# A decoder layer's first output stage: the residual on GpSimd, the norm on ScalarE, and a deeper order over eight groups

## Chip, cores and metric

The kernel runs on one core of a Trainium2 chip. The time is the device time of one launch in microseconds (us), the median of several runs. The profile is that of one execution. The engines are TensorE (PE; PEld is its weight load), VectorE (DVE), ScalarE (ACT), GpSimd (POOL) and SyncE (SP), which issues the DMAs.

## The reference

One decoder layer with a layer norm behind each of three parts: a recurrent time mix, a cross attention over a context of 1444 rows, and a mixture of eight experts. x is 32 batches x 100 steps x 128 channels, the context 32 x 1444 x 128, all in fp32. The change lies between the recurrence and the cross attention:

```python
# time mix, after the recurrence over 100 steps (wkv: batch, step, head, 8)
mean = jnp.mean(wkv, axis=(1, 3), keepdims=True)       # per batch and head
var = jnp.mean(jnp.square(wkv - mean), axis=(1, 3), keepdims=True)
wkv_n = ((wkv - mean) / jnp.sqrt(var + 1e-05)).reshape(Bx, Tx, Cx)
wkv_n = wkv_n * gn_weight + gn_bias
out = (wkv_n @ W_o.T + b_o) * g                        # g = silu(x_g @ W_g.T + b_g)
# around it
x = _layernorm(x + out)
q = x @ Wq + bq                                        # first step of the cross attention
x = _layernorm(x + softmax(q k^T / sqrt(8)) v @ Wo + bo)
x = _layernorm(x + experts(x))
```

## The kernel before

The program has four stages: the input projections; the recurrence on VectorE, beside which TensorE and ScalarE project keys and values of all batches and SyncE stores them; the output stage of the time mix; then attention over 32 batches and the experts over eight groups of four batches. Each engine has one in-order queue, which is the order of the code of its block; semaphores join them. Nothing is reordered by a scheduler, so the order of the loops is the order of the work.

The output stage is what changes. `wkv` has batch and head group on the partitions, step by step in the free dimension. VectorE makes its statistics (L1261, L1264), ScalarE the root (L887), VectorE the reciprocal (L1269), normalises in four instructions, one for each head (L1272), and turns it into `wkvT`, channels on the partitions (L1275). Then come NG = 8 groups of G = 4 batches, GT = 400 columns each:

- `output_projection`, TensorE L559, `wog` x `wkvT`, into PSUM bank 0 or 1;
- `gated`, VectorE L1282: adds the bias, multiplies by the gate `gT`, into `og`. `gT` lies step first (t, b), as the projections made it, so a group's 400 values are read with a stride;
- `residual`, TensorE L569 and L570: for each batch, `og` and x, each as a matmul with the identity, summed in PSUM bank 2 or 3; this also turns the result to steps on the partitions;
- `x1_stats`, VectorE L1291 and L1294; `x1_std`, ScalarE L899; `x1_norm`, VectorE L1303 and L1305 (four instructions), into `x1`;
- `q_projection`, TensorE: four transposes of `x1` (L578) into bank 4 or 5, ScalarE's copy `x1T_copy` (L894), the projection (L583) into bank 6 or 7, ScalarE's `q_copy` (L904) into `qT`;
- `q_max`, VectorE L1312, the largest |q| of each batch.

The loops run one group ahead: TensorE does the projection of group g+1, the residual of g, then all of `q_projection` of g-1, in which it waits for ScalarE's copy in the middle. Two buffers of each kind alternate.

After the groups VectorE sets two tiles (L1328, L1329), takes a bound from the keys of batch 0 (L1337, L1340) and spreads q over the heads (L1344, `spread_q`). TensorE starts the attention's scores (L601) when the maxima, the sets and the spread are done; ScalarE takes exponentials (L923) of PSUM banks 0 to 6, and TensorE multiplies them with the values (L615).

## Time and profile before

| what | us |
|---|---|
| median of 3 runs | 1186.55 (1186.33 to 1186.76) |
| the profiled execution | 1186.35 |
| its span in the trace | 1184.6 |
| TensorE busy | 1113.3 (94%) |
| ScalarE busy | 878.2 (74%) |
| VectorE busy | 593.4 (50%) |
| GpSimd busy | 102.0 (9%) |

The span holds the instructions; the 1.75 us around it belong to the launch. Busy shares are means over stages with different limits, so the tables by window and the timeline say more than these shares. A group of instructions is named by its line in the kernel. "x4" counts instructions, and a number in brackets is the idle time of that engine just before, with what ended it.

### The profile page before, as it was taken

Reading aid. Unit: us, or ns where it says so; the run is one execution under the profiler, and the core shown is the slowest. Engines: PE = TensorE matmul, PEld = TensorE weight load, DVE = VectorE, ACT = ScalarE, POOL = GpSimd, SP = SyncE. Lnnn points to the kernel's source line nnn. Section 1 sums busy time; section 2 is a strip of 40 time slices with the busy share of each in tenths; the row PEclk is TensorE's granted clock in tenths of the full one; section 3 lists DMA queues with packets and bytes.
Section 4 is the critical chain, followed back from the end, with each engine's and each line's share of the span. In section 5 each row is a group of like instructions: output and inputs, shape, how many; then the busy total and the mean of one; then the engine's idle time right before and its main releaser. Section 6 shows DMA issues by size and latency. Waiting matters only on the chain.

```text
span 1184.6 us, 30580 instructions
## 1 busy us (share of the span) xinstructions
PE 1113.3 (94%) x11511; PEld 575.8 (49%) x11511; DVE 593.4 (50%) x1861; ACT 878.2 (74%) x1333; POOL 102.0 (9%) x157
## 2 busy tenths in 40 slices
PE   7879999938799999999999999999999996999997
PEld 3547666627444444444444444444444442777775
DVE  7999999997512213122131221312213122688886
ACT  4657665631489899899898989989999895555654
POOL 2242455520000000000000000000000000000000
PEclk9999999979899999999999999999999998899999
DMA  4578999940212213122131221212222110000000
GB/s 157 182 274 313 411 392 390 359 167 1 55 57 86 81 59 106 55 84 80 59 106 55 85 79 61 103 55 87 77 63 101 55 55 2 1 15 7 7 14 15
DMA packets 32174, 130.58 MB, mean 110 GB/s; under 512 B 4369, under 2 KB 11517, under 8 KB 32125
## 3 DMA queue, kind: packets, MB, share of 16 engines
q1 hardware_dynamic: 32124, 129.98, 30.9%
q8 instruction: 24, 0.39, 0.1%
q14 instruction: 26, 0.21, 0.1%
HBM read 76.36 MB, written 53.61 MB: 110 GB/s over the span
## 4 chain that ended last, share of the span: by engine, by line
PE 74%; DVE 21%; issue 3%; ACT 1%; DMA 0%; DVEq 0%; POOL 0%; SPq 0%; ACTq 0%
PE ps L601 30%; PE ps L615 26%; PE ps L753 5%; DVE ps L1214 4%; PE ps L741 4%; PE ps L746 4%; DVE ps L1207 3%; DVE arena L1205 3%; DVE arena L1195 3%; PE ps L597 1%; DVE arena L1208 1%; DVE arena L1065 1%; PE ps L570 1%; PE ps L734 1%; DVE arena L1093 1%
## 5 line engine op out<-in xcount | busy, mean ns | idle before, releaser
L923 ACT ACTIVATE arena<-ps 128x400 f32<-128x400 f32 (+4 forms) x864 | 610.2, 761 | 70.0 <-PE ps L601 41.1
L601 PE MATMUL ps<-arena 32*128 32x400 f32 (+1 forms) x3072 | 383.1, 545 | 4.9 <-DVE arena L1344 4.9
L615 PE MATMUL ps<-arena 128*18 128x200 f32 x6144 | 335.8, 336 | 0.2 <-ACT arena L923 0.2
L615 PEld LDWEIGHTS ps<-arena 128*18 128x18 f32 x6144 | 142.1, 96 | 261.7 <-issue 115.1
L1348 DVE COPY arena<-ps 128x400 f32<-128x400 f32 x32 | 18.4, 574 | 381.2 <-PE ps L615 381.2
L601 PEld LDWEIGHTS ps<-arena 32*128 32x128 f32 (+1 forms) x3072 | 127.1, 177 | 135.0 <-ACT arena L923 102.5
L515 PEld LDWEIGHTS ps<-wv_s,arena 128*128 128x128 f32 (+1 forms) x768 | 90.0, 190 | 24.6 <-DMA arena<-ctxT_dram 11.9
L515 PE MATMUL ps<-wv_s,arena 128*128 128x128 f32 (+1 forms) x768 | 98.3, 282 | 3.7 <-DMA arena<-ctxT_dram 3.7
L520 PE MATMUL ps<-arena,wk_s 128*128 128x482 f32 (+1 forms) x192 | 85.1, 578 | 0.0
L1020 POOL TENSOR_TENSOR arena<-arena 128x256 f32<-128x256 f32 x100 | 72.7, 727 | 129.2 <-DVE arena L1205 128.5
L1551 DVE SCALAR_TENSOR_TENSOR arena<-ps,arena 100x128 f32<-100x128 f32 x256 | 71.7, 342 | 23.0 <-PE ps L753 21.0
L753 PEld LDWEIGHTS ps<-arena 128*100 128x100 f32 x512 | 62.6, 167 | 17.8 <-issue 9.5
L1364 DVE TENSOR_TENSOR xo<-ps,x_all 100x128 f32 (+1 forms) x32 | 9.3, 291 | 121.6 <-PE ps L597 121.6
L958 ACT ACTIVATE arena<-ps,arena 128x400 f32<-128x400 f32 x64 | 37.8, 590 | 40.4 <-PE ps L741 39.3
L753 PE MATMUL ps<-arena 128*100 128x128 f32 x512 | 65.5, 273 | 0.0
L746 PE MATMUL ps<-arena 128*128 128x400 f32 x128 | 55.5, 515 | 0.1
L741 PE MATMUL ps<-arena 128*128 128x400 f32 x128 | 55.2, 524 | 0.0
L839 ACT ACTIVATE arena<-ps 128x512 f32<-128x512 f32 (+1 forms) x66 | 34.8, 562 | 26.1 <-PE ps L515 20.2
L1337 DVE TENSOR_REDUCE kabs<-arena 128x1 f32<-128x1444 f32 x32 | 52.7, 1647 | 0.2 <-DMA arena<-k_d 0.2
L846 ACT ACTIVATE arena<-ps,vecc 128x482 f32<-128x482 f32 (+1 forms) x66 | 43.3, 662 | 11.7 <-PE ps L520 5.7
L520 PEld LDWEIGHTS ps<-arena,wk_s 128*128 128x128 f32 x192 | 34.5, 189 | 35.6 <-issue 32.5
L964 ACT ACTIVATE arena<-ps,arena 128x400 f32<-128x400 f32 x64 | 37.9, 593 | 18.6 <-PE ps L746 16.0
(162 smaller groups left out, 940.4 us busy)
## 6 DMA issues: line engine op xcount, KB each, us to landing
arena<-v_d SPq DMA_DIRECT2D x30, 864.0 KB, 4.5
arena<-ctxT_dram SPq DMA_DIRECT2D x32, 722.0 KB, 8.6
arena<-k_d SPq DMA_DIRECT2D x30, 722.0 KB, 4.1
v_d<-arena SPq DMA_DIRECT2D x22, 864.0 KB, 9.9
k_d<-arena SPq DMA_DIRECT2D x22, 722.0 KB, 11.4
v_d<-x_all SPq DMA_DIRECT2D x10, 864.0 KB, 11.7
k_d<-x_all SPq DMA_DIRECT2D x10, 722.0 KB, 12.5
out_dram<-arena SPq DMA_DIRECT2D x8, 200.0 KB
```

The source lines that it names most:

```text
L515: last = nc.tensor.matmul(ps[0:m, i, t % 4 * C:(t % 4 + 1) * C], ctx_s[u][:, t * 128:t * 128 + m], wv_s[:], start=True, stop=True)
L520: nc.tensor.matmul(ps[:, 3 + i, 0:KC[i]], wk_s[:], ctx_s[u][:, o:o + KC[i]], start=True, stop=True).then_inc(kv_posted, 1)
L601: return nc.tensor.matmul(ps[0:m, bank, 0:4 * T], kT[u][lo:lo + 32, t * 128:t * 128 + m], qbd[u][lo:lo + 32, :, :], start=True, stop=True)
L615: last = nc.tensor.matmul(ps[32 * j:32 * j + 2 * VW, ACC, un * 200:un * 200 + 200], vst[u][0:m, t, c:c + 2 * VW], pexp[t % 3][0:m, o:o + 200],
L741: nc.tensor.matmul(ps[:, 2 + e % 2, 0:GT], wexp[0][:, e, :], x2T[u][:, :], start=True, stop=True).then_inc(h1_posted, 1)
L746: nc.tensor.matmul(ps[:, 4 + e % 2, 0:GT], wexp[1][:, e, :], h1[e % 2][:, :], start=True, stop=True).then_inc(h2_posted, 1)
L753: last = nc.tensor.matmul(ps[0:T, 6 + e % 2, b * C:(b + 1) * C], h2[e % 2][:, b * T:(b + 1) * T], wexp[2][:, e, :], start=True, stop=True)
L923: nc.scalar.activation(pexp[t % 3][0:m, 4 * T * lo:4 * T * hi].rearrange("p (a n) -> p a n", a=hi - lo), ps[0:m, bank:bank + hi - lo, 0:4 ...
L1020: nc.gpsimd.tensor_tensor(rprod.rearrange("p (h i j) -> p h i j", h=4, i=D), state[t % 2].rearrange("p (h i j) -> p h i j", h=4, i=D), rkv ...
L1214: V.tensor_reduce(err, p[:, :, :, :], AX.X, ALU.add).then_inc(recur, 1)
L1337: V.tensor_reduce(kabs[:, u:u + 1], kT[u][:, :], AX.X, ALU.max, apply_absolute_value=True).then_inc(chain, 1)
L1551: last = V.scalar_tensor_tensor(x2[u][:, b, :], ps[0:T, 6 + e % 2, b * C:(b + 1) * C], cw[u][:, b, e:e + 1], x2[u][:, b, :], ALU.mult, ALU ...
```

## The change

Eight edits, all in or beside the output stage:

1. A second copy of x, batch first, comes as the input `xT_b`; SyncE loads it over `xTt` (as `xb`) once all input projections are done.
2. GpSimd adds it to `og` in place. TensorE's residual of eight matmuls a group becomes four plain transposes of `og` (`tokens_first`).
3. ScalarE writes the gate batch first, so that `gated` reads 400 neighbours.
4. The layer norm's four normalising instructions move from VectorE to ScalarE, as scale and shift; VectorE makes the shift (`x1_shift`).
5. The three loops run deeper: in turn k TensorE does the transposes of x1 of group k-3, the projection of k, the turn of k-1, and the q projection of k-3; ScalarE and VectorE likewise from k to k-4.
6. `q_projection` uses one PSUM bank, 6, so that bank 7 is free.
7. The group norm is split at step 52: VectorE normalises and turns the first 52 steps, ScalarE normalises the other 48, which VectorE then turns.
8. The two sets and batch 0's `spread_q` move into the last full turn of VectorE's loop; TensorE no longer waits for the maxima, and waits for the last q copy only before the second tile of scores.

```diff
@@ -102,6 +102,7 @@
+GN_CUT = 52
 BANKS = 7
@@ -225,6 +226,7 @@
         xTt = view(carve((T + 1) * B), (T + 1) * B)
+        xb = xTt[:, 0:B * T]
         over_ctx = at[0]
@@ -439,6 +446,9 @@
+            sp.wait_ge(proj_done, NUN + NCK)
+            sp.dma_start(xb, xT_b).then_inc(xb_in, 16)
+
             def load_k(b, u):
@@ -559,39 +569,39 @@
-            def residual(g, u):
-                pe.wait_ge(og_ready, g + 1)
+            def tokens_first(g, u):
+                pe.wait_ge(summed, g + 1)
                 if g >= 2:
                     pe.wait_ge(x1_ready, g - 1)
-                xb = xTt.rearrange("p (t b) -> p b t", b=B)
                 for b in range(G):
-                    o = ps[0:T, 2 + u, b * C:(b + 1) * C]
-                    nc.tensor.matmul(o, og[u][:, b * T:(b + 1) * T], ident[:], start=True, stop=False)
-                    last = nc.tensor.matmul(o, xb[:, g * G + b, 1:T + 1], ident[:], start=False, stop=True)
+                    last = nc.tensor.transpose(ps[0:T, 2 + u, b * C:(b + 1) * C], og[u][:, b * T:(b + 1) * T], ident[:])
                 last.then_inc(x1p_posted, 1)
...
-            def q_projection(g, u):
+            def channels_first(g, u):
                 pe.wait_ge(x1_ready, g + 1)
...
                 last.then_inc(x1T_posted, 1)
+
+            def q_projection(g, u):
                 pe.wait_ge(x1T_ready, g + 1)
-                if g >= 2:
-                    pe.wait_ge(q_ready, g - 1)
-                nc.tensor.matmul(ps[:, 6 + u, 0:GT], wq_s[:], x1T[u][:, :], start=True, stop=True).then_inc(q_posted, 1)
+                if g:
+                    pe.wait_ge(q_ready, g)
+                nc.tensor.matmul(ps[:, 6, 0:GT], wq_s[:], x1T[u][:, :], start=True, stop=True).then_inc(q_posted, 1)
...
             pe.wait_ge(wog_ready, 1)
-            pe.wait_ge(wkv_ready, 1)
-            output_projection(0, 0)
-            for g in range(NG):
-                if g + 1 < NG:
-                    output_projection(g + 1, (g + 1) % 2)
-                residual(g, g % 2)
-                if g:
-                    q_projection(g - 1, (g - 1) % 2)
-            q_projection(NG - 1, 1)
+            pe.wait_ge(wkv_ready, 2)
+            for k in range(NG + 3):
+                if k >= 3:
+                    channels_first(k - 3, (k - 3) % 2)
+                if k < NG:
+                    output_projection(k, k % 2)
+                if 1 <= k <= NG:
+                    tokens_first(k - 1, (k - 1) % 2)
+                if k >= 3:
+                    q_projection(k - 3, (k - 3) % 2)
@@ -651,6 +661,8 @@
                 for t in range(KT):
+                    if first and t == 1:
+                        pe.wait_ge(q_ready, NG)
                     for g in range(4):
@@ -664,7 +676,6 @@
-            pe.wait_ge(qabs_ready, NG)
             pe.wait_ge(acc_cleared, 2)
@@ -787,7 +798,8 @@
                         act.wait_ge(kk_done, NSP)
-                    nc.scalar.activation(gT[:, 32 * t0:32 * (t0 + n)], src, ACT.Silu, bias=vecc[:, 5:6]
+                    nc.scalar.activation(gT.rearrange("p (b t) -> p t b", b=B)[:, t0:t0 + n, :],
+                                         src.rearrange("p (t b) -> p t b", b=B), ACT.Silu, bias=vecc[:, 5:6]
                                          ).then_inc(evacuated, 1)
@@ -886,6 +898,11 @@
                                  ACT.Sqrt, bias=eps_s[:]).then_inc(std_ready, 1)
+            act.wait_ge(gn_shift, 1)
+            for h in range(4):
+                w = wkv[:, GN_CUT + 1:T + 1, 8 * h:8 * h + 8]
+                last = nc.scalar.activation(w, w, ACT.Identity, scale=small[:, 84 + h:85 + h], bias=small[:, 88 + h:89 + h])
+            last.then_inc(gn_done, 1)
@@ -899,19 +916,32 @@
-            def q_copy(g, u):
+            def x1_norm(g, u):
+                act.wait_ge(shift_ready, g + 1)
+                if g == 0:
+                    act.wait_ge(v_out[NB3 - 1], 16 * len(range(NB3 - 1, B - KEEP, NB3)))
+                    act.wait_ge(k_out[NB3 - 1], 16 * len(range(NB3 - 1, B - KEEP, NB3)))
+                o = 32 * u
+                for b in range(G):
+                    last = nc.scalar.activation(x1[:, g * G + b, :], ps[0:T, 2 + u, b * C:(b + 1) * C], ACT.Identity,
+                                                scale=bst[0:T, o + 12 + b:o + 13 + b],
+                                                bias=bst[0:T, o + 16 + b:o + 17 + b])
+                last.then_inc(x1_ready, 1)
+
+            def q_copy(g):
                 act.wait_ge(q_posted, g + 1)
-                nc.scalar.activation(qT[:, g * GT:(g + 1) * GT], ps[:, 6 + u, 0:GT], ACT.Identity, bias=vecc[:, 0:1]
+                nc.scalar.activation(qT[:, g * GT:(g + 1) * GT], ps[:, 6, 0:GT], ACT.Identity, bias=vecc[:, 0:1]
                                      ).then_inc(q_ready, 1)
...
-            for g in range(NG):
-                if g:
-                    x1T_copy(g - 1, (g - 1) % 2)
-                x1_std(g)
-                if g:
-                    q_copy(g - 1, (g - 1) % 2)
-            x1T_copy(NG - 1, 1)
-            q_copy(NG - 1, 1)
+            for k in range(NG + 4):
+                if k >= 4:
+                    q_copy(k - 4)
+                if 2 <= k < NG + 2:
+                    x1_std(k - 2)
+                if 3 <= k < NG + 3:
+                    x1T_copy(k - 3, (k - 3) % 2)
+                if 2 <= k < NG + 2:
+                    x1_norm(k - 2, k % 2)
@@ -1026,6 +1056,12 @@
                         scale_r((t + 2) // 4)
+
+            pool.wait_ge(xb_in, 16)
+            for g in range(NG):
+                pool.wait_ge(og_ready, g + 1)
+                nc.gpsimd.tensor_tensor(og[g % 2][:, :], og[g % 2][:, :], xb[:, g * GT:(g + 1) * GT], ALU.add
+                                        ).then_inc(summed, 1)
@@ -1267,21 +1303,24 @@
             link(V.reciprocal(small[:, 84:88], small[:, 80:84]))
+            means = small[:, 64:72].rearrange("p (h n) -> p h n", n=2)[:, :, 0]
+            V.scalar_tensor_tensor(small[:, 88:92], means, -1.0, small[:, 84:88], ALU.mult, ALU.mult).then_inc(gn_shift, 1)
             for h in range(4):
-                w = wkv[:, 1:T + 1, 8 * h:8 * h + 8]
+                w = wkv[:, 1:GN_CUT + 1, 8 * h:8 * h + 8]
                 last = V.tensor_scalar(w, w, small[:, 64 + 2 * h:65 + 2 * h], small[:, 84 + h:85 + h],
...
             link(last)
-            V.transpose(wkvT.rearrange("p (b t) -> p t b", b=B), wkv[:, 1:T + 1, :]).then_inc(wkv_ready, 1)
+            turned_wkv = wkvT.rearrange("p (b t) -> p t b", b=B)
+            V.transpose(turned_wkv[:, 0:GN_CUT, :], wkv[:, 1:GN_CUT + 1, :]).then_inc(wkv_ready, 1)
+            dve.wait_ge(gn_done, 1)
+            V.transpose(turned_wkv[:, GN_CUT:T, :], wkv[:, GN_CUT + 1:T + 1, :]).then_inc(wkv_ready, 1)
             base2 = n_pre + n[0]
...
                     dve.wait_ge(x1p_posted, g - 1)
-                V.scalar_tensor_tensor(og[u].rearrange("p (b t) -> p b t", b=G),
-                                       ps[:, u, 0:GT].rearrange("p (b t) -> p b t", b=G), bo2[:],
-                                       gT.rearrange("p (t b) -> p b t", b=B)[:, g * G:(g + 1) * G, :],
+                V.scalar_tensor_tensor(og[u][:, :], ps[:, u, 0:GT], bo2[:], gT[:, g * GT:(g + 1) * GT],
                                        ALU.add, ALU.mult).then_inc(og_ready, 1)
@@ -1294,18 +1333,12 @@
-            def x1_norm(link, g, u):
-                if g == 0:
-                    dve.wait_ge(v_out[NB3 - 1], 16 * len(range(NB3 - 1, B - KEEP, NB3)))
-                    dve.wait_ge(k_out[NB3 - 1], 16 * len(range(NB3 - 1, B - KEEP, NB3)))
+            def x1_shift(link, g, u):
                 dve.wait_ge(std_ready, g + 2)
...
                 link(V.reciprocal(bst[0:T, o + 12:o + 16], bst[0:T, o + 8:o + 12]))
-                for b in range(G):
-                    last = V.tensor_scalar(x1[:, g * G + b, :], ps[0:T, 2 + u, b * C:(b + 1) * C],
-                                           bst[0:T, o + 2 * b:o + 2 * b + 1], bst[0:T, o + 12 + b:o + 13 + b],
-                                           ALU.subtract, ALU.mult)
-                last.then_inc(x1_ready, 1)
+                V.scalar_tensor_tensor(bst[0:T, o + 16:o + 20], bst[0:T, o:o + 8].rearrange("p (b n) -> p b n", n=2)[:, :, 0],
+                                       -1.0, bst[0:T, o + 12:o + 16], ALU.mult, ALU.mult).then_inc(shift_ready, 1)
@@ -1313,20 +1346,24 @@
             link, n = chained(dve, chain, base2)
-            gated(0, 0)
-            for g in range(NG):
-                if g + 1 < NG:
-                    gated(g + 1, (g + 1) % 2)
-                x1_stats(link, g, g % 2)
-                if g >= 2:
-                    q_max(g - 2)
-                x1_norm(link, g, g % 2)
-            q_max(NG - 2)
-            q_max(NG - 1)
+            def spread_q(b, u):
+                return V.tensor_tensor(qbd[u][:, :, :], qT[:, bass.ds(b * T, T)].unsqueeze(1).broadcast_to([C, Q4, T]),
+                                       headmask[:].unsqueeze(2).broadcast_to([C, Q4, T]), ALU.mult)
+
+            for k in range(NG + 4):
+                if 2 <= k < NG + 2:
+                    x1_shift(link, k - 2, k % 2)
+                if k >= 4:
+                    q_max(k - 4)
+                if k < NG:
+                    gated(k, k % 2)
+                if 1 <= k <= NG:
+                    x1_stats(link, k - 1, (k - 1) % 2)
+                if k == NG:
+                    V.memset(acc_s[:, :, :], 1.0).then_inc(acc_cleared, 1)
+                    V.memset(ps[:, ACC, :], 0.0).then_inc(acc_cleared, 1)
+                    spread_q(0, 0).then_inc(qbd_ready, 1)
             base2 += n[0]
-
-            V.memset(acc_s[:, :, :], 1.0).then_inc(acc_cleared, 1)
-            V.memset(ps[:, ACC, :], 0.0).then_inc(acc_cleared, 1)
             dve.wait_ge(acc_cleared, 2)
@@ -1339,10 +1376,6 @@
                                 ).then_inc(kbound_ready, 1)
-
-            def spread_q(b, u):
-                return V.tensor_tensor(qbd[u][:, :, :], qT[:, bass.ds(b * T, T)].unsqueeze(1).broadcast_to([C, Q4, T]),
-                                       headmask[:].unsqueeze(2).broadcast_to([C, Q4, T]), ALU.mult)
@@ -1389,7 +1422,6 @@
             score_bound(0, 0, base2)
-            spread_q(0, 0).then_inc(qbd_ready, 1)
             base2 += 1
```

Where instructions stand now. First TensorE's queue in the middle of the groups; L569 and L570 are the two halves of the residual, L578 the transposes of x1, L583 the q projection, L559 the output projection. Before:

```order
L578 MATMUL ps<-ident,x_all 128x100 [waits x1_ready]
L578 MATMUL ps<-ident,x_all 128x100 x3
L583 MATMUL ps<-arena,wq_s 128x400 [waits x1T_ready]
L559 MATMUL ps<-arena,wog 128x400 [waits og_ready]
L569 MATMUL ps<-ident,arena 100x128 [waits x1_ready,og_ready]
L570 MATMUL ps<-ident,arena 100x128
L569 MATMUL ps<-ident,arena 100x128
L570 MATMUL ps<-ident,arena 100x128
L569 MATMUL ps<-ident,arena 100x128
L570 MATMUL ps<-ident,arena 100x128
L569 MATMUL ps<-ident,arena 100x128
L570 MATMUL ps<-ident,arena 100x128
```

Now, with L585 the transposes of x1, L569 the output projection, L577 the transposes of the sum and L592 the q projection:

```order
L585 MATMUL ps<-ident,x_all 128x100 [waits x1T_ready,x1_ready]
L585 MATMUL ps<-ident,x_all 128x100 x3
L569 MATMUL ps<-arena,wog 128x400 [waits og_ready]
L577 MATMUL ps<-ident,arena 100x128 [waits x1_ready,summed]
L577 MATMUL ps<-ident,arena 100x128 x3
L592 MATMUL ps<-arena,wq_s 128x400 [waits q_ready,x1T_ready]
```

The eight residual matmuls became four transposes that wait for GpSimd's sum, and the q projection stands two pieces behind the transposes whose copy it needs.

VectorE's queue for one middle group, before (L1303 reciprocal, L1305 normalising, L1282 gating, L1291 and L1294 statistics, L1312 maximum):

```order
L1303 RECIPROCAL arena<-arena 100x4 [waits std_ready]
L1305 TENSOR_SCALAR x_all<-ps,arena 100x128 [waits chain]
L1305 TENSOR_SCALAR x_all<-ps,arena 100x128 x3
L1282 SCALAR_TENSOR_TENSOR arena<-ps,bo,xo 128x400 [waits x1p_posted,o_posted]
L1291 BN_STATS arena<-ps 100x6 [waits x1p_posted]
L1291 BN_STATS arena<-ps 100x6 x3
L1294 BN_AGGR arena<-arena 100x2 [waits chain]
L1294 BN_AGGR arena<-arena 100x2 x3
L1312 TENSOR_REDUCE qabs<-arena 128x4 [waits q_ready]
```

Now (L1339 reciprocal, L1340 shift, L1345 maximum, L1323 gating, L1330 and L1333 statistics):

```order
L1339 RECIPROCAL arena<-arena 100x4 [waits std_ready]
L1340 SCALAR_TENSOR_TENSOR arena<-arena 100x4 [waits chain]
L1345 TENSOR_REDUCE qabs<-arena 128x4 [waits q_ready]
L1323 SCALAR_TENSOR_TENSOR arena<-ps,bo,xo 128x400 [waits x1p_posted,o_posted]
L1330 BN_STATS arena<-ps 100x6 [waits x1p_posted]
L1330 BN_STATS arena<-ps 100x6 x3
L1333 BN_AGGR arena<-arena 100x2 [waits chain]
L1333 BN_AGGR arena<-arena 100x2 x3
L1339 RECIPROCAL arena<-arena 100x4 [waits std_ready]
```

The four normalising instructions have left, and each reciprocal, which waits for ScalarE's root, stands right behind the statistics that the root is made of.

The end of VectorE's groups, before (L1328 and L1329 sets, L1337 and L1340 the bound, L1344 the spread):

```order
L1303 RECIPROCAL arena<-arena 100x4 [waits std_ready]
L1305 TENSOR_SCALAR x_all<-ps,arena 100x128 [waits chain]
L1305 TENSOR_SCALAR x_all<-ps,arena 100x128 x3
L1312 TENSOR_REDUCE qabs<-arena 128x4 [waits q_ready] x2
L1328 MEMSET arena 128x512
L1329 MEMSET ps 128x512
L1337 TENSOR_REDUCE kabs<-arena 128x1 [waits kv_copied,acc_cleared]
L1340 TENSOR_TENSOR kbound<-kabs,qabs 128x1 [waits chain]
L1344 TENSOR_TENSOR arena<-arena,headmask 128x400
```

Now (L1363 and L1364 sets, L1350 the spread):

```order
L1363 MEMSET arena 128x512
L1364 MEMSET ps 128x512
L1350 TENSOR_TENSOR arena<-arena,headmask 128x400
L1339 RECIPROCAL arena<-arena 100x4 [waits std_ready]
L1340 SCALAR_TENSOR_TENSOR arena<-arena 100x4 [waits chain]
L1345 TENSOR_REDUCE qabs<-arena 128x4 [waits q_ready] x3
L1374 TENSOR_REDUCE kabs<-arena 128x1 [waits kv_copied,acc_cleared]
L1377 TENSOR_TENSOR kbound<-kabs,qabs 128x1 [waits chain]
```

Sets and spread stand ahead of the last group's reciprocal, the bound behind everything.

## Rows read from the trace of the kernel before

**Rows 1.** Windows: engines busy by stage; columns PE, PEld, DVE, ACT, POOL, clock, DMA share, GB/s.
```profile
283.00:316.00 33.00, 23.09 (x130) 17.53 (x129) 25.61 (x88) 10.26 (x20) 0.00 (x0) 0.91 0.07 20
316.00:990.00 674.00, 673.95 (x9210) 275.15 (x9214) 154.57 (x341) 607.12 (x861) 0.00 (x0) 1.00 0.22 74
```

**Rows 2.** Timeline, group norm: start us, us, engine, line, operation, [idle before, releaser].
```profile
258.75 2.52 DVE L1272 TENSOR_SCALAR arena<-arena 128x800 f32<-128x800 f32 x4
261.30 5.80 DVE L1275 STREAM_TRANSPOSE arena<-arena 128x3200 f32<-128x3200 f32 x1
...
267.25 3.01 PE L559 MATMUL ps<-arena,wog 128*128 128x400 f32 x4 [19.68 <-DVE arena L1275]
```

**Rows 3.** Timeline, one group from reciprocal to reciprocal, all engines but those left out.
```profile
288.15 0.17 DVE L1303 RECIPROCAL arena<-arena 100x4 f32<-100x4 f32 x1
...
288.36 1.37 DVE L1305 TENSOR_SCALAR x_all<-ps,arena 100x128 f32<-100x128 f32 x4
...
289.64 0.88 DVE L1282 SCALAR_TENSOR_TENSOR arena<-ps,bo,xo 128x400 f32<-128x400 f32 x1
...
291.28 0.89 DVE L1291 BATCH_NORM_STATS2 arena<-ps 100x6 f32<-100x128 f32 x4 [0.77 <-PE ps L570]
291.63 0.50 ACT L894 ACTIVATE arena<-ps 128x400 f32<-128x400 f32 x1 [2.68 <-PE ps L578]
...
292.18 0.94 PE L583 MATMUL ps<-arena,wq_s 128*128 128x400 f32 x2 [0.59 <-ACT arena L894]
...
292.50 0.54 DVE L1312 TENSOR_REDUCE qabs<-arena 128x4 f32<-128x400 f32 x1
292.62 0.30 ACT L899 ACTIVATE arena<-arena,eps_s 100x4 f32<-100x4 f32 x1 [0.49 <-DVE arena L1294]
...
292.96 0.17 DVE L1303 RECIPROCAL arena<-arena 100x4 f32<-100x4 f32 x1
```

**Rows 4.** Groups by form of the stage, 266 to 316 us: count, busy, mean ns.
```profile
L570 PE MATMUL ps<-ident,arena 128*100 128x128 f32 x64 | 16.4, 340 | 0.0
...
L904 ACT ACTIVATE arena<-ps,vecc 128x400 f32<-128x400 f32 x8 | 4.7, 592 | 3.0 <-PE ps L583 3.0
...
L578 PE MATMUL ps<-ident,x_all 100*128 100x100 f32 x32 | 4.2, 252 | 2.0 <-DVE x_all L1305 2.0
```

**Rows 5.** Timeline, from the last projection to the attention.
```profile
309.48 1.49 PE L583 MATMUL ps<-arena,wq_s 128*128 128x400 f32 x2 [0.59 <-ACT arena L894]
...
311.62 1.28 ACT L923 ACT_TABLE_LOAD   x1
...
312.25 0.48 DVE L1328 MEMSET arena<- 128x512 f32 x1
...
315.13 0.57 DVE L1344 TENSOR_TENSOR arena<-arena,headmask 128x400 f32<-128x400 f32 x1
...
315.85 4.84 PE L601 MATMUL ps<-arena 32*128 32x400 f32 x24 [4.88 <-DVE arena L1344]
...
317.55 4.55 ACT L923 ACTIVATE arena<-ps 128x400 f32<-128x400 f32 x7 [4.65 <-PE ps L601]
...
320.62 0.88 PE L615 MATMUL ps<-arena 128*18 128x200 f32 x16
```

**Rows 6.** Groups by form of the whole trace, ScalarE and GpSimd.
```profile
L1020 POOL TENSOR_TENSOR arena<-arena 128x256 f32<-128x256 f32 x100 | 72.7, 727 | 129.2 <-DVE arena L1205 128.5 <-DVE arena L1195 0.8
...
L795 ACT ACTIVATE arena<-ps,vecc 128x128 f32<-128x128 f32 x3 | 1.1, 367 | 0.0
```

**Rows 7.** Windows of one microsecond; the clock is the third number from the right.
```profile
272.00:273.00 1.00, 1.00 (x8) 1.00 (x8) 0.00 (x0) 0.00 (x0) 0.00 (x0) 0.91 0.00 0
...
309.00:310.00 1.00, 0.52 (x1) 0.30 (x2) 0.00 (x0) 0.43 (x1) 0.00 (x0) 0.87 0.00 0
```

**Rows 8.** Windows before the recurrence ends.
```profile
240.00:245.00 5.00, 5.00 (x31) 3.61 (x30) 5.00 (x17) 3.62 (x7) 2.54 (x4) 1.00 0.20 84
245.00:250.00 5.00, 2.57 (x10) 1.29 (x8) 5.00 (x18) 3.49 (x6) 1.82 (x3) 1.00 0.27 111
```

8 lines of the change are left out of this document (7 added, 1 removed).

## The prediction

> **What bounds the kernel now.** I read the stage table first, because the change touches one stage only. From 316.0 us on TensorE is busy 673.95 of 674.00 us; in the 33 us before it nobody is: TensorE 23.09, VectorE 25.61, ScalarE 10.26 [rows 1]. So that stretch is a chain of hand-overs, and shortening it moves everything behind it forward. The timeline says where it begins and ends. VectorE's normalisation and turn end when TensorE starts its first output projection at 267.25 [rows 2]. ScalarE's first exponential of the attention runs at 317.55 [rows 5]. Between them lie 50.3 us: eight groups and a tail. In one group [rows 3] the reciprocal stands at 288.15 and again at 292.96, so a group costs 4.81 us: 38.5 of the 50.3. In it the reader should see that VectorE's statistics waited 0.77 us for TensorE's second residual matmul, and ScalarE's copy 2.68 us for TensorE's transposes: TensorE's queue is the pace, with 64 instructions each for the two residual halves, of which 340 ns is the mean of one, beside 32 for the 32 transposes [rows 4].
>
> **The group norm, split.** Before, four VectorE instructions over 800 elements (2.52 us from 258.75) and a turn of 5.80 us [rows 2] follow each other: 8.5 us to 267.25. Now VectorE takes 52 of 100 steps: 2.52 x 0.52 = 1.3 us, a tiny instruction of about 0.2 ahead of them for ScalarE's shift, then turns of 3.0 and 2.8 us. ScalarE's 48 steps are four instructions over 384 elements. The row nearest is 592 ns for 400 elements with one per-partition operand [rows 4]; with a second one I take 680, so 2.7 us from about 259.0, done at 261.7, 1.6 us before the first turn ends at 263.4. Covered. If ScalarE took over 4.3 us, the second turn would wait. Sum 1.3 + 0.2 + 5.8 + 0.2 for hand-overs = 7.5: TensorE starts at 266.3, **-1.0 us**.
>
> **The group loop.** Removed from TensorE: 16 instructions a group with the identity (two passes for each of 8 matmuls); added: 4 transposes. L578 does such transposes, 4 a group. VectorE loses the four normalising instructions (1.37 us a group) and gains a tiny one (0.2). Its gating read gT with a stride, 0.88 us; now it reads in a row. The bounds are 0.57, which VectorE's spread of q takes for the same 128x400 from memory [rows 5], and 0.88, if the stride cost nothing [rows 3]; the new instruction has the spread's form of access but one operand more, in PSUM, so I take **0.70**. GpSimd gets the add: 727 ns for 256 elements [rows 6], so 400 give 1.14 us. ScalarE gets four normalising instructions over 128 elements with two per-partition operands. One such with one operand has 367 ns [rows 6]; with a second I take 0.45 and, since neighbours overlap by about 0.1, 1.5 us for four. Bounds 1.1 (no price for the second operand) and 2.4 (0.6 each, none overlapping).
>
> The code's order says who waits. VectorE now goes: scale and shift of group k-2, maximum of k-4, gating of k, statistics of k-1, and the next scale waits for ScalarE's root of those statistics. So one turn of VectorE's ring is reciprocal and shift 0.33 + maximum 0.46 (292.50 to 292.96) + gating 0.62 + statistics 1.22 (291.28 to 292.50) + 0.12 to ScalarE's root + 0.30 + 0.04 back [rows 3] = **3.09 us**. TensorE's ring at full clock is two projections at 0.75, two sets of transposes at 0.42: 2.3. ScalarE's is 0.5 + 0.2 + 0.4 + 1.5 = 2.6 plus hand-overs. GpSimd 1.14. So VectorE with one ScalarE round trip sets the pace. ScalarE has the least room: its normalising must end 0.3 to 0.4 us before the next statistics do, or the root comes late.
>
> The first group pays its chain in full. TensorE starts at 1.2 GHz as before, when the clock rose only some 5 us after the first projection (0.91 in the microsecond 272 to 273 [rows 7]): projection 1.6, gating 0.7, add 1.1, transposes 0.7, statistics 1.3, root 0.3, scale and shift 0.4, normalising 1.5, transposes 0.5, copy 0.5, projection 0.94, copy 0.59: 10.1, with eleven hand-overs of 0.05 and half a microsecond behind group 1's work **11.2 us**. Then seven turns of 3.09 = 21.6. At k=8 the two memsets and group 0's spread (0.48 + 0.50 + 0.57 = 1.55) stand ahead of the last scale; the turns without gating and the unhurried last maximum give as much back. The last projection of before ran at the low clock, 1.49 us against 0.94 (the clock fell in 309 to 310, in a drain where TensorE worked 0.52 of that microsecond [rows 7]); the new drain is thinner still, so I add 0.7. Sum 11.2 + 21.6 + 0.7 = 33.5 us, against 311.60 - 267.25 = 44.35: **-10.8 us**.
>
> **The tail.** Before, after the last q copy (ends 311.60) come a maximum, two memsets, a bound's reduction of 1.66 and the spread, then TensorE at 315.85, and the exponential 5.95 us after the copy [rows 5]. Now memsets and spread are done, and TensorE's first four scores stand right behind its last projection. ScalarE goes from the copy to its table load of 1.28 us, and at 1.31 us after the copy the scores have long been there, even at the low clock (24 instructions in 4.84 us, so eight in 1.6 us [rows 5]): **-4.6 us**. The first product with the values began 3.07 us after the first exponential, since its scores were late; now it waits for three exponentials and the scores of the third tile, about 2.4: **-0.6 us**. From there TensorE is full as before.
>
> **Costed at nothing.** SyncE's load of the second copy of x (128 x 3200 x 4 B = 1.6 MB) stands behind the last key store and ahead of the kept stores; the DMA engines are busy only 0.20 between 240 and 245 and 0.27 in the five us after [rows 8], and the first add comes at about 269. Without that gap it would only push the kept stores, and nothing before the experts' load waits for those. The seven SiLU writes of ScalarE go to memory with a stride now; TensorE worked 2.57 of the five us from 245 and then sat idle [rows 8] until 267.25 [rows 2], while VectorE was still in the recurrence, so some microseconds of delay to that queue are covered; uncovered, each would cost itself. The wait for the stores moves from VectorE to ScalarE; they have ended long before.
>
> **Sum.** -1.0 - 10.8 - 4.6 - 0.6 = -17.0. The profiled execution took 1186.35 us, 1184.6 of it in the span; the median of the three runs, 1186.55, is 0.2 above. Forecast **1169.4 us**; its own range, from the bounds of gating (-0.6, +1.1) and normalising (-0.9, +1.0) and the start of the attention, is 1167.3 to 1171.3.
>
> **Rivals.**
> (a) *TensorE's clock falls in the middle.* Before, TensorE worked 23.09 of 33 us [rows 1]; now it would 2.3 of 3.09, about the same share, but of that only 1.5 is projections, the rest transposes. For: the clock did fall in the drain, where only one projection and one set of transposes were left to a group [rows 5, 7]. Against: there it waited for a whole round of the other engines, and the new gaps are under 0.5 us each. At 1.2 GHz a group costs TensorE 2 x 1.4 + 2 x 0.6 = 4.0 us, 0.9 more than VectorE's ring. From the third group on it costs 2.6, through all eight 5.0: 1172.0, at worst 1174.4. The Trainium skill speaks for this rival: "TensorE: Matmul & The Clock Gate", Part 4: PE-mode transpose, says that a transpose does not count as work for the clock. By that rule half of the new loop's TensorE time would not hold the clock up and the time would be that of this rival; no row here separates it, since the residual's matmuls were never taken away.
> (b) *The change doesn't do what it says at the gating*: reading in a row is no cheaper than 0.88. The ring is 3.27: +1.1, 1170.5.
> (c) *ScalarE becomes the bound.* If an instruction with two per-partition operands costs 0.6 and doesn't overlap, its ring is 0.5 + 0.2 + 0.4 + 2.4 and hand-overs, 3.8: +0.7 x 7 = 4.9, 1174.3. For: two operands have no row. Against: one operand added only some 90 ns (592 against 500, where the copy of the same size has none [rows 3, 4]). For the second operand only a page has a price: the Trainium skill, "ScalarE: Activation LUTs", What ACT_TABLE_LOAD costs, gives 93 ns for each such operand; by it four take about 1.6, and the sum would be 1169.5.
> (d) *Slower than before: GpSimd becomes the bound.* Every group now passes through one add on GpSimd, and eight in a row cannot overlap. If one took T, the stage would be 2.4 to the first, 8T, and some 10 us from the last to the first exponential; that is as long as before at T = 4.9 us, and slower beyond. Its rows say 2.84 ns an element, so T = 1.1; it would need four times that, for instance if GpSimd were locked out while VectorE works. In the recurrence it ran at 727 ns beside a busy VectorE. At T = 6: 1195.
>
> **How the numbers follow.** Forecast with its range 0.52, (a) 0.27, (b) 0.10, (c) 0.07, (d) 0.02, and 0.02 for a gain that is lost at the attention's start. (a), (b) and (c) all lie within 1166.5 to 1174.8. 0.2% (2.4 us) is about what a measurement of this kernel can tell from no change: only (d) and part of the last case are not faster by that.
>
> **What would show it.** Right: TensorE's first output projection at 266.3; GpSimd's adds 1.1 us each; statistics every 3.1 us with VectorE's reciprocal waiting for ScalarE's root; the table load straight behind the last q copy at about 299.7 and the first exponential near 301. Wrong: a granted clock of 0.50 between 275 and 290, ScalarE's root waiting behind the normalising, gaps on VectorE before the statistics that GpSimd or TensorE ends, or a longer attention.

## The result, and the profile after

| | before | after |
|---|---|---|
| median, us | 1186.65 (1186.33 to 1188.21, 4 runs) | 1174.61 (1173.35 to 1175.36, 4 runs) |
| the profiled execution | 1186.35 | 1174.53 |
| its span | 1184.6 | 1172.7 |
| TensorE's first output projection | 267.25 | 266.63 |
| one group, reciprocal to reciprocal | 4.81 | 2.97 |
| first exponential | 317.55 | 300.77 |
| first product with the values | 320.62 | 303.65 |
| VectorE's copy of batch 0's sums | 341.00 | 324.04 |
| of batch 1's, of batch 31's | 362.14, 994.40 | 346.33, 982.73 |

The ratio is 0.9895 (95% interval 0.9878 to 0.9912): faster by 1.05%. The forecast was 1169.4, its wide range 1166.5 to 1174.8: the time lies 0.2 us under the upper end of the wide range, and outside the forecast's own range, 1167.3 to 1171.3. The table says where to look. As far as batch 0's sums the kernel is 16.96 us ahead, as forecast (17.0). Behind batch 1 (batches are counted from 0 to 31) it is 15.81 ahead and stays so to batch 30; behind batch 31 it is 11.67. So 1.15 and 4.13 us, 5.3 together, are lost in two places inside the attention, which the change doesn't touch.

The stage itself first. The timeline of the kernel after, the group norm (columns as in [rows 2], which these answer to):

```profile
258.94 1.71 DVE L1310 TENSOR_SCALAR arena<-arena 128x416 f32<-128x416 f32 x4
259.06 2.50 ACT L904 ACTIVATE arena<-arena 128x384 f32<-128x384 f32 x4 [0.44 <-DVE arena L1307]
260.68 3.11 DVE L1314 STREAM_TRANSPOSE arena<-arena 128x1664 f32<-128x1664 f32 x1
263.64 2.85 DVE L1316 STREAM_TRANSPOSE arena<-arena 128x1536 f32<-128x1536 f32 x1
```

ScalarE's part ends at 261.56, two microseconds before VectorE needs it. One group of the loop, answering to [rows 3], all engines:

```profile
284.14 0.18 DVE L1339 RECIPROCAL arena<-arena 100x4 f32<-100x4 f32 x1 [0.37 <-ACT arena L916]
284.23 0.60 PE L577 MATMUL ps<-ident,arena 128*100 128x128 f32 x4
284.35 0.16 DVE L1340 SCALAR_TENSOR_TENSOR arena<-arena 100x4 f32<-100x4 f32 x1
284.43 0.56 DVE L1345 TENSOR_REDUCE qabs<-arena 128x4 f32<-128x400 f32 x1
284.55 1.51 ACT L926 ACTIVATE x_all<-ps,arena 100x128 f32<-100x128 f32 x4
284.66 0.84 PE L592 MATMUL ps<-arena,wq_s 128*128 128x400 f32 x2
284.91 0.62 DVE L1323 SCALAR_TENSOR_TENSOR arena<-ps,bo,xo 128x400 f32<-128x400 f32 x1
285.45 0.88 DVE L1330 BATCH_NORM_STATS2 arena<-ps 100x6 f32<-100x128 f32 x4
285.61 1.04 POOL L1063 TENSOR_TENSOR arena<-arena 128x400 f32<-128x400 f32 x1 [1.94 <-DVE arena L1323]
285.93 0.61 ACT L933 ACTIVATE arena<-ps,vecc 128x400 f32<-128x400 f32 x1
286.11 0.56 PE L585 MATMUL ps<-ident,x_all 100*128 100x100 f32 x4 [0.61 <-ACT x_all L926]
286.37 0.38 DVE L1333 BATCH_NORM_AGGREGATE arena<-arena 100x2 f32<-100x6 f32 x4
286.51 0.86 PE L569 MATMUL ps<-arena,wog 128*128 128x400 f32 x2
286.78 0.30 ACT L916 ACTIVATE arena<-arena,eps_s 100x4 f32<-100x4 f32 x1 [0.24 <-DVE arena L1333]
286.98 0.48 ACT L911 ACTIVATE arena<-ps 128x400 f32<-128x400 f32 x1
287.11 0.18 DVE L1339 RECIPROCAL arena<-arena 100x4 f32<-100x4 f32 x1 [0.36 <-ACT arena L916]
```

VectorE works without a gap from one reciprocal to the end of the statistics and then waits 0.36 for ScalarE's root. TensorE waits 0.61 for ScalarE's normalising and no engine's idle time here ends on TensorE. ScalarE has 0.24 us of idle time left in 2.97: it is nearly the bound as well. The end of the stage, answering to [rows 5]:

```profile
297.13 1.70 PE L592 MATMUL ps<-arena,wq_s 128*128 128x400 f32 x2 [0.59 <-ACT arena L911]
298.76 4.96 PE L611 MATMUL ps<-arena 32*128 32x400 f32 x24
298.87 0.59 ACT L933 ACTIVATE arena<-ps,vecc 128x400 f32<-128x400 f32 x1 [1.79 <-PE ps L592]
299.48 1.28 ACT L953 ACT_TABLE_LOAD   x1
300.77 4.55 ACT L953 ACTIVATE arena<-ps 128x400 f32<-128x400 f32 x7
303.65 0.88 PE L625 MATMUL ps<-arena 128*18 128x200 f32 x16
```

Then the two losses. TensorE alone, where its loop over pairs of batches begins, and behind the loop:

```profile
342.73 1.04 PE L611 MATMUL ps<-arena 32*128 32x400 f32 x8 [0.73 <-issue]
...
977.42 0.52 PE L625 MATMUL ps<-arena 36*18 36x200 f32 x6 [0.23 <-ACT arena L953]
980.88 1.49 PE L625 MATMUL ps<-arena 36*18 36x200 f32 x10 [2.94 <-issue]
```

"issue" means that the engine waited for nothing that the profile shows. It stood in the middle of eight matmuls of the same kind (an fp32 matmul is two passes, so x6 and x10 are three and five of them), whose data lay ready. The only transfer there is this one (DMA queues, 976 to 980 us; packets, MB, share):

```profile
q8 instruction: 1, 0.02, 1.7%
```

It is a piece of some engine's program; the view doesn't say whose. It was on its way at 978.5, 0.6 us after TensorE had stopped and 2.4 before it went on. Between 400 and 970 us, in the loop, there is no such packet, before or after. And behind the gap the clock is down (windows as in [rows 1], columns the same):

```profile
978.00:981.00 3.00, 0.12 (x4) 0.12 (x7) 0.00 (x0) 0.00 (x0) 0.00 (x0) 0.92 0.02 5
981.00:983.00 2.00, 1.73 (x13) 0.53 (x9) 0.38 (x2) 0.00 (x0) 0.00 (x0) 0.50 0.00 0
```

### The profile page after: what moved, and what is told of

Same layout as the page of the kernel before. It is cut to its first block, busy times and chain, and to the rows that moved or that the text cites. A ratio compares the mean times of both kernels' runs of the same rounds, so it can differ in the third digit from the quotient of the medians.

```text
span 1172.7 us, 30415 instructions
## 1 busy us (share of the span) xinstructions
PE 1100.8 (94%) x11415; PEld 559.1 (48%) x11415; DVE 581.3 (50%) x1839; ACT 892.3 (76%) x1369; POOL 110.2 (9%) x165
## 4 chain that ended last, share of the span: by engine, by line
PE 73%; DVE 22%; issue 3%; ACT 1%; DMA 0%; POOL 0%; DVEq 0%; SPq 0%; ACTq 0%; POOLq 0%
PE ps L611 30%; PE ps L625 26%; PE ps L764 5%; DVE ps L1250 4%; PE ps L752 4%; PE ps L757 4%; DVE ps L1243 3%; DVE arena L1241 3%; DVE arena L1231 3%; PE ps L607 1%; DVE arena L1244 1%; DVE arena L1101 1%; PE ps L745 1%; DVE arena L1129 1%; DVE arena L1247 1%
```

## The experiments

Two questions: what takes the 5.3 us, and is the stage's gain made as the forecast said. All kernels ran against the kernel before; the half-width of a ratio's interval is 0.0012 to 0.0024, and 0.003 in a_shallow. The kernel before took 1186.79 beside a_fill191, a_fill64, b_fill65 and a_gate_strided, 1187.24 beside a_norm_dve, a_residual_pe, a_tail_late and a_warm, 1187.04 beside a_fill32 and 1188.27 beside a_shallow, a_pool_twice and a_best, so across these sets the ratio compares better than the median. "30 to 31" is the time between the copies of the last two batches' sums.

| kernel | median, us | ratio | a group | first exp | 30 to 31 |
|---|---|---|---|---|---|
| before | 1186.65 | | 4.81 | 317.55 | 19.71 |
| after | 1174.61 | 0.9895 | 2.97 | 300.77 | 23.84 |
| a_fill64 | 1170.26 | 0.9862 | 2.97 | 299.36 | 19.71 |
| a_fill191 | 1178.85 | 0.9939 | 2.97 | 307.74 | 19.71 |
| b_fill65 | 1190.87 | 1.0031 | 4.81 | 317.42 | 24.03 |
| a_fill32 | 1173.85 | 0.9886 | 2.97 | 302.32 | 22.12 |
| a_gate_strided | 1177.05 | 0.9920 | 3.24 | 303.68 | 23.85 |
| a_norm_dve | 1177.62 | 0.9920 | 4.18 | 308.61 | 19.71 |
| a_residual_pe | 1174.20 | 0.9891 | 3.46 | 304.67 | 19.71 |
| a_shallow | 1174.67 | 0.9890 | 3.5 | 306.35 | 19.72 |
| a_pool_twice | 1174.89 | 0.9890 | 3.27 | 303.89 | 19.71 |
| a_tail_late | 1172.16 | 0.9874 | 2.97 | 303.09 | 19.72 |
| a_warm | 1168.31 | 0.9842 | 2.97 | 298.76 | 19.71 |
| a_best | 1169.20 | 0.9846 | 2.97 | 298.19 | 19.71 |

### TensorE's program, moved

`passed(pe)` is one semaphore increment that nobody waits for. In a_fill191, a_fill64 and a_fill32 the number is 191, 64 and 32; in b_fill65, made from the kernel before, 65:

```diff
             pe.wait_ge(kv_copied, KV * B)
+            for _ in range(191):
+                passed(pe)
```

> The changed kernel with 191 semaphore increments on TensorE's queue, put in its idle time at 248 us before the first output projection. By the difference of the two programs, the change took 191 TensorE instructions away from ahead of the attention's loop; this gives the number back, and nothing else.
>
> Theory F (the loss is a late fetch of TensorE's code, decided by where the loop stands in the instruction stream): in the changed kernel the fetch of 16 KB that TensorE needs behind the loop falls at 978 us, and TensorE stands 2.94 us with nothing to wait for, and its clock falls to 0.50 behind that. Here the gap of 2.94 us at the loop's exit is gone, the last batch's sums come 21.1 us behind the ones before, not 23.8, and the time is 4 us shorter, about 1170.5.
>
> Rival G (the gap comes from the attention starting earlier, with an engine or the DMA queues in another state): the gap stays, 1174.6.
>
> The Trainium skill, page 'Runtime: NRT & Kernel Launch', section Instruction fetch mechanics, says that instructions come in blocks of 16 KiB, 256 instructions, and that a branch breaks the prefetch in sequence. It speaks for F.

> The same with 64 increments. By theory F the gap at the exit depends on how many instructions are left from the loop's end to the next block's border. In the changed kernel TensorE did 6 matmuls behind the loop (some 28 instructions) and then stood; 64 more instructions ahead of the loop move the border 64 earlier relative to it, so that it lies inside the loop and the next one is 220 instructions behind the exit: no gap, time about 1170.5, as with 191, or less, if the stall of 0.73 us at the loop's entry goes too. By rival G the time is 1174.6. If a gap stays here and goes with 191, blocks are of another size than I think.

> The kernel before, with 65 increments at the same place (256 less 191), so that its loop stands at the changed kernel's place within a block of 256. Theory F: the gap appears in the kernel before as well, some 3 us at the loop's exit, the clock falls behind it, and the time is about 4 us longer, 1190.5. Rival G: nothing changes, 1186.6.

a_fill64 gave 1170.26, the expected number; b_fill65 gave the kernel before the same two stalls, and 4 us. TensorE in b_fill65, at its loop's entry and exit:

```profile
359.43 1.04 PE L603 MATMUL ps<-arena 32*128 32x400 f32 x8 [0.72 <-issue]
...
993.78 0.52 PE L617 MATMUL ps<-arena 36*18 36x200 f32 x6 [0.23 <-ACT arena L925]
997.43 1.49 PE L617 MATMUL ps<-arena 36*18 36x200 f32 x10 [3.13 <-issue]
```

They stand at the same matmuls as in the changed kernel, 17 us later, in a program whose output stage is the old one. In a_fill64 and a_fill191 TensorE has no wait of the kind "issue" in the attention, and the last two sums are 19.71 us apart, as in the kernel before (not the 21.1 that was expected). Rival G is out: how far the loop stands from the program's start decides. The trace agrees with the rule of the Trainium skill that the expectation names as far as it goes: the packet has 0.02 MB, and the two kernels with the stalls at the same matmuls, 191 instructions less and 65 more than the kernel before, lie 256 apart. What is shown is the place. That the engine waits for a fetch is the reading that fits place and packet; no run shows it by itself, and a_fill64, which has no gap, has such a packet at 977.5 too.

a_fill191 missed its time for a reason that I had priced at nothing. TensorE's first output projection there:

```profile
274.87 1.67 PE L571 MATMUL ps<-arena,wog 128*128 128x400 f32 x2 [29.83 <-issue]
```

29.83 us of idle time for 191 increments: 0.156 us each, and only 21.5 us were free. The projection began 8.24 us late, which covers the 4 us that the missing gap gave.

The last of these runs asked whether the position can be computed.

> The changed kernel with 32 increments, half of those that took the exit gap away. A matmul in fp32 is two weight loads and two passes in the trace, four instructions in the stream. In the changed kernel the gap stands behind 8 + 3 = 11 matmuls of the last two tiles (some 46 instructions with the waits; the 28 that I gave for a_fill64 left out the tile ahead of the wait). Theory F: with 32 instructions more ahead of the loop, the border lies 32 instructions, that is 8 matmuls, earlier behind the exit: the gap stands behind 3 matmuls of the last tile but one (6 passes in the trace), and if the fetch starts at the exit it is longer by what those 8 matmuls take, 0.9 us, so 3.7 to 3.9 us. Time: the half clock behind it covers 8 matmuls more, about 1175.5. Rival (some increments as such, or the time they take, cure the gap): it is gone or smaller, 1170 to 1173.

TensorE behind the loop in a_fill32:

```profile
976.19 1.55 PE L627 MATMUL ps<-arena 128*18 128x200 f32 x30
979.87 1.31 PE L627 MATMUL ps<-arena 128*18 128x200 f32 x18 [2.12 <-issue]
```

16 of the 30 passes belong to the tile in the loop, so the gap stands behind 7 matmuls instead of 11: it moved the right way, by 4 and not by 8, and it is shorter (2.12), not longer. The stall at the loop's entry is gone. So 32 increments don't cure the gap, against the rival, but my picture of a fetch that starts at the exit is wrong too. The time, 1173.85, lies between the two expected and decides nothing: in the profiled execution the clock was at half for 3 us in the third group as well, and the first exponential came 3.0 us later than in a_fill64. In the changed kernel the last tile's wait for ScalarE stands between the exit and the gap, in a_fill32 it stands behind the gap; a sequencer that reads ahead of TensorE and is held by such a wait would explain both lengths, but no run separates that.

### The parts of the stage

The kernels from here on but a_gate_strided carry about 64 instructions of filling (a_residual_pe its 192 of matmuls), so they compare with a_fill64.

a_gate_strided writes `gT` step first again, and `gated` reads it so:

```diff
-                V.scalar_tensor_tensor(og[u][:, :], ps[:, u, 0:GT], bo2[:], gT[:, g * GT:(g + 1) * GT],
+                V.scalar_tensor_tensor(og[u].rearrange("p (b t) -> p b t", b=G),
+                                       ps[:, u, 0:GT].rearrange("p (b t) -> p b t", b=G), bo2[:],
+                                       gT.rearrange("p (t b) -> p b t", b=B)[:, g * G:(g + 1) * G, :],
...
```

> The changed kernel with one edit undone: ScalarE writes the gate step first again and VectorE's gating reads it with a stride (before: 0.88 us, after: 0.63). TensorE's program is that of the changed kernel, so the loss at the attention's loop stays the same. My theory of the group loop: VectorE's ring (reciprocal, maximum, gating, statistics, ScalarE's root) sets the pace, so every 0.01 us on the gating counts once per group: 2.97 + 0.25 = 3.22 us per group, the first exponential 8 x 0.25 = 2.0 us later at 302.8, time 1176.6. Rival: the ring has slack for it (the reciprocal waits 0.36 us for ScalarE's root, and a longer gating on VectorE could be swallowed by it): under 0.5 us in all, 1174.8.

Gating took 0.88 and the group 3.24 (reciprocals at 286.88 and 290.12), +0.27: every hundredth on VectorE counts. The first exponential came 2.9 us later, not 2.0, and the time was 1177.05 against 1176.6 expected. The clock is in that: in the profiled execution it stayed at 0.50 until 279 us, against 270 in the changed kernel, and the third group took 4.51 (275.90 to 280.41).

a_norm_dve has the old `x1_norm` on VectorE in the place of `x1_shift`, and ScalarE's is gone:

```diff
...
-                V.scalar_tensor_tensor(bst[0:T, o + 16:o + 20], bst[0:T, o:o + 8].rearrange("p (b n) -> p b n", n=2)[:, :, 0],
-                                       -1.0, bst[0:T, o + 12:o + 16], ALU.mult, ALU.mult).then_inc(shift_ready, 1)
...
+                for b in range(G):
+                    last = V.tensor_scalar(x1[:, g * G + b, :], ps[0:T, 2 + u, b * C:(b + 1) * C],
+                                           bst[0:T, o + 2 * b:o + 2 * b + 1], bst[0:T, o + 12 + b:o + 13 + b],
+                                           ALU.subtract, ALU.mult)
+                last.then_inc(x1_ready, 1)
```

> The changed kernel with 64 increments (1170.3) and the normalising back on VectorE, as it was before (four instructions, 1.37 us a group, behind the reciprocal); the deep order stays. Theory (VectorE's ring is the pace, ScalarE had room): the shift goes (0.16), 1.37 comes in, so the group costs 2.97 - 0.16 + 1.37 = 4.18 us, eight of them 9.7 more: 1180.0. Rival (the pace is the round trip of one group through all engines, in which the normalising takes its time wherever it stands): the norm's 1.5 on ScalarE was in the loop of 2.97 already, so nothing changes or it gets faster: 1170.

```profile
284.52 0.18 DVE L1339 RECIPROCAL arena<-arena 100x4 f32<-100x4 f32 x1 [0.36 <-ACT arena L918]
284.74 1.37 DVE L1344 TENSOR_SCALAR x_all<-ps,arena 100x128 f32<-100x128 f32 x4
...
288.70 0.18 DVE L1339 RECIPROCAL arena<-arena 100x4 f32<-100x4 f32 x1 [0.36 <-ACT arena L918]
```

4.18 us a group, to the hundredth, and the first exponential 9.25 later (9.7 expected). The time is only 7.4 longer: from the first exponential to the end this kernel took 2.9 us less than a_fill64. 1.4 of that lies ahead of batch 0's sums, where a_fill64's first scores and products ran at half clock (5.72 us for the first 24 passes against 4.96 here), and 1.4 behind the attention. There it is the clock as well: it was at 0.50 from 980.5 to 997 in a_fill64, from 988.8 to 1002 here. The same two matmuls of the first experts, in a_fill64 and then in a_norm_dve:

```profile
994.23 1.54 PE L759 MATMUL ps<-arena 128*128 128x400 f32 x2
995.57 1.54 PE L754 MATMUL ps<-arena 128*128 128x400 f32 x2
...
1001.63 1.17 PE L759 MATMUL ps<-arena 128*128 128x400 f32 x2
1002.64 0.83 PE L754 MATMUL ps<-arena 128*128 128x400 f32 x2
```

Two matmuls further on (997.71 and 1003.99) a_fill64 is 19.93 us behind its last batch's sums and a_norm_dve 18.53: that is the whole 1.4.

a_residual_pe gives GpSimd's add back to TensorE, in the deep order:

```diff
...
-                    last = nc.tensor.transpose(ps[0:T, 2 + u, b * C:(b + 1) * C], og[u][:, b * T:(b + 1) * T], ident[:])
+                    o = ps[0:T, 2 + u, b * C:(b + 1) * C]
+                    nc.tensor.matmul(o, og[u][:, b * T:(b + 1) * T], ident[:], start=True, stop=False)
+                    last = nc.tensor.matmul(o, xb[:, (g * G + b) * T:(g * G + b + 1) * T], ident[:], start=False, stop=True)
...
```

> The changed kernel without GpSimd's add: TensorE makes the residual with the identity again, og and x from the batch-first copy, eight matmuls a group, in the deep order. That is 192 TensorE instructions more ahead of the loop, as before the change, so the exit gap should be absent. TensorE at full clock: two projections 1.5, transposes of x1 0.42, the residual 2.27 (288.83 to 291.08 before): 4.2 us a group against VectorE's ring of 2.97, and one round of hand-overs less for the add. Theory (the removal of TensorE's work gave most of the loop's gain): 4.2 us a group, 8 x 1.25 = 10 later, time 1180. Rival (the deeper order alone gave it, by covering TensorE's wait for ScalarE's copy of 0.59 us a group): then before's 4.81 less 0.6, the same 4.2. The two agree on the number; what is told apart is whether the wait before the q projection is gone while TensorE is full. If the group still costs 4.8, the order gave nothing.

TensorE is full, and the group costs 3.46, not 4.2:

```profile
287.38 0.38 PE L580 MATMUL ps<-ident,arena 128*100 128x128 f32 x2
287.60 0.38 PE L581 MATMUL ps<-ident,arena 128*100 128x128 f32 x2
```

A matmul of x from the batch-first copy takes 0.38, as the one of `og`, and they follow at 0.22; from the old copy one of x took 0.51 in the kernel before, and a pair 0.56. So of the 1.84 us that a group got shorter, GpSimd's add is 0.49; 1.35 come from the order, the norm and gating off VectorE, and the new layout of x, with TensorE still doing the sum. Such shares don't add up: each kernel takes one edit back and leaves the others.

a_shallow runs the loops in the order of before; TensorE's part of it:

```diff
-            for k in range(NG + 3):
-                if k >= 3:
-                    channels_first(k - 3, (k - 3) % 2)
-                if k < NG:
-                    output_projection(k, k % 2)
-                if 1 <= k <= NG:
-                    tokens_first(k - 1, (k - 1) % 2)
-                if k >= 3:
-                    q_projection(k - 3, (k - 3) % 2)
+            output_projection(0, 0)
+            for g in range(NG):
+                if g + 1 < NG:
+                    output_projection(g + 1, (g + 1) % 2)
+                tokens_first(g, g % 2)
+                if g:
+                    channels_first(g - 1, (g - 1) % 2)
+                    q_projection(g - 1, (g - 1) % 2)
+            channels_first(NG - 1, 1)
+            q_projection(NG - 1, 1)
```

> The changed kernel with 64 increments (1170.3), with the group loops back in the order of before (one group ahead; TensorE waits for ScalarE's copy between the transposes of x1 and the q projection), and GpSimd's add, ScalarE's normalising and the rest as changed; the two sets and the spread stand behind VectorE's last scale. Theory (the order is worth a part of the loop): the ring is then ScalarE's: transposes of x1 0.56, copy 0.5, root 0.3, scale and shift 0.36 + 0.3, normalising 1.5, with hand-overs 3.5 us a group against 2.97; 8 x 0.5 = 4 more, less 1 for a drain that is one turn shorter: 1173.3. Rival (the gain is all from taking work off TensorE and VectorE, the deep order adds only length): the same ring of 3.0 and a shorter drain, 1170 or less.

Reciprocals at 281.87, 285.28, 288.85 and 292.26: 3.4 to 3.6, as expected, so the deeper order is worth some 0.5 us a group. The median, 1174.67, is 1.4 above the 1173.3 expected. The kernel before was 1.5 slower beside it as well (1188.27 against 1186.79), its runs spread from 1171.67 to 1178.53, and in the profiled one the clock was at half from 275 to 281.

a_pool_twice puts a second add of the same size ahead of each of GpSimd's (`xg` is the same part of `xb`):

```diff
...
+                nc.gpsimd.tensor_tensor(rsc[:, :], og[g % 2][:, :], xg, ALU.add).then_inc(pool_step, 1)
+                pool.wait_ge(pool_step, g + 1)
```

> The changed kernel with 64 increments (1170.3); GpSimd does a second add of the same size ahead of each one, into a place that nobody reads, so an add is 1.03 us later. Theory (an add lies beside VectorE's next gating and has 0.54 us of room: gating ends at 288.22, GpSimd's add at 289.33, the transposes at 290.0, the statistics begin at 290.57): 1.1 us more, with the hand-over between, take 0.55 us from each group, so 3.5 us a group, and 1.1 once in the first: 1175.8. Rival (d) of the forecast had GpSimd harmless as far as its own ring, 2 x 1.1 = 2.2 a group, is under VectorE's: 1171.4, the first group alone.

```profile
285.66 1.03 POOL L1070 TENSOR_TENSOR arena<-arena 128x400 f32<-128x400 f32 x1
...
286.04 0.18 DVE L1346 RECIPROCAL arena<-arena 100x4 f32<-100x4 f32 x1 [0.36 <-ACT arena L920]
286.25 0.46 DVE L1347 SCALAR_TENSOR_TENSOR arena<-arena 100x4 f32<-100x4 f32 x1
```

Theory and rival were both wrong on the cause. The group costs 3.27, and no statistics wait in it: in a full turn there were 1.1 us of room, not 0.54 (I had measured at the last turn, which has no gating). The 0.30 lies in VectorE's own tiny scale-and-shift instruction: 0.46 instead of 0.16 while GpSimd's second add runs, and 0.16 again in the last turn (296.96), beside no add. The Trainium skill, "SBUF — State Buffer", Who interferes with whom, says that a VectorE instruction with two inputs from memory contends with a GpSimd one that reads memory, since its second input comes through the shared interface; the row agrees, since the instruction ends (286.71) only when the add does (286.69).

a_tail_late moves sets and spread back behind the last maximum:

```diff
-                if k == NG:
-                    V.memset(acc_s[:, :, :], 1.0).then_inc(acc_cleared, 1)
-                    V.memset(ps[:, ACC, :], 0.0).then_inc(acc_cleared, 1)
-                    spread_q(0, 0).then_inc(qbd_ready, 1)
             base2 += n[0]
+            V.memset(acc_s[:, :, :], 1.0).then_inc(acc_cleared, 1)
+            V.memset(ps[:, ACC, :], 0.0).then_inc(acc_cleared, 1)
+            spread_q(0, 0).then_inc(qbd_ready, 1)
```

> The changed kernel with 64 increments (1170.3), and the two sets and batch 0's spread of q behind VectorE's last maximum, as before the change; TensorE's waits stay as changed. VectorE's last turn gets rid of 1.55 us, which bring the last scale forward by 1.15; against that the scores wait for the maximum (0.46), the sets (0.98) and the spread (0.48) behind the last q copy. First exponential 1.2 us later than 299.36, at 300.6: 1171.5. If the sets in the last turn cost nothing there (the rival, as my forecast had it), it is 2.3 us later and 1172.6.

The time, 1172.16, lies between the two expected. The first exponential ran 4.64 us behind the start of the last q copy against 1.90, and the last scale (VectorE's reciprocal for the last group) 2.61 behind the one before against 3.58: +2.74 - 0.97 = +1.8, between the two. The first exponential came 3.7 later, since the whole stage was 1.9 later already: the clock fell in the middle of the groups (TensorE, granted clock third from the right).

```profile
266.00:270.00 4.00, 3.00 (x4) 0.50 0.00 0
275.00:276.00 1.00, 1.00 (x5) 0.63 0.00 0
276.00:278.00 2.00, 2.00 (x7) 0.50 0.00 0
278.00:279.00 1.00, 1.00 (x5) 0.66 0.00 0
```

### A version that beats both

a_warm gives TensorE matmuls that nobody reads, before the first projection and in the drain; they are also the 64 instructions. a_best moves the two sets behind VectorE's second turn of the group norm (L1316) and the spread behind the last scale as well; the cut shows a_warm's edit.

```diff
+            pe.wait_ge(gn_shift, 1)
+            for _ in range(12):
+                nc.tensor.matmul(ps[:, 2, 0:234], ident[:], gT[:, 0:234], start=True, stop=True)
             pe.wait_ge(wog_ready, 1)
...
                     q_projection(k - 3, (k - 3) % 2)
+                if k == NG + 1:
+                    for _ in range(4):
+                        nc.tensor.matmul(ps[:, 0, 0:170], ident[:], gT[:, 0:170], start=True, stop=True)
```

> The changed kernel with 16 matmuls more on TensorE, whose results nobody reads: 12 of 234 columns in the wait for VectorE's turns (from 259.0 us) and 4 of 170 columns in the drain, behind the last but one q projection. They are 64 instructions, so the loop stands where it stood with 64 increments (1170.3), and the gap at the loop's exit should be gone here too.
>
> Theory C (TensorE's clock costs at both ends of the stage): with the changed kernel the clock was 0.50 in the four microseconds from the first output projection, and it fell again in the drain or behind it, where the first 24 score matmuls then took 4.96 to 5.72 us. With TensorE at work before both, the first projection ends 0.8 us earlier, the scores are not at half clock, and the first product with the values starts 1 to 2 us earlier: 1168.3.
>
> Rival: the chain through VectorE, GpSimd and ScalarE sets the first group and the attention's start, and TensorE's clock only shortens its idle time: 1170.3 as with the increments.

> The changed kernel with the 16 matmuls that nobody reads (1168.3), and with VectorE's two sets moved to its idle 1.1 us behind the second turn, and the spread of q for batch 0 behind the last scale. In the kernels so far the last scale stood 3.57 us behind the one before, because the sets and the spread were ahead of it; now 2.6. Theory (the last scale is on the path to the last q projection and so to the attention): first exponential 0.95 us earlier than 298.76, time 1167.3. Rival (the last group's path runs through TensorE and ScalarE and the sets were hidden, as my forecast had it): 1168.3.

The window of the stage in a_warm (TensorE's busy time, then the clock):

```profile
266.00:303.00 37.00, 26.68 (x152) 1.00 0.10 28
```

And its first projections in the timeline:

```profile
266.66 1.58 PE L569 MATMUL ps<-arena,wog 128*128 128x400 f32 x4 [1.02 <-DVE arena L1322]
```

The clock is whole throughout, two projections take 1.58 instead of 3.00, and the product with the values begins at 301.64, 1.37 before a_fill64: 0.60 of it stands at the first exponential already, 0.77 comes behind it. a_warm's 1168.31 is faster than both kernels beyond their intervals; against a_fill64 the intervals meet. a_best's last scale came 2.62 behind the one before, but its exponential only 0.57 earlier, and its time, 1169.20, can't be told from a_warm's, so neither 1167.3 nor 1168.3 is confirmed. The best of these times is 1.6% under the kernel before.

## Why the prediction was right, and where not

- **Group norm.** Forecast 266.3, found 266.63: -0.62 instead of -1.0. The step that failed is 2.52 x 0.52 = 1.3: four instructions on 52% of the elements took 1.71, so a part of their time is fixed. ScalarE was covered, 2.50 against 2.7. VectorE entered the stage 0.1 later than before.
- **Group loop.** From the first projection to the end of the last q copy (299.46) 32.83 against 33.5. The ring was the right one, and a_gate_strided and a_norm_dve show it: 2.97 against 3.09, mostly since gating took 0.62 and not 0.70. Normalising (four in 1.50, 457 ns each, 90 more than the 367 with one operand) and the add (1.03 against 1.14) were sized well. The last projection took 1.70 at the low clock, as allowed for with 0.7.
- **Tail.** The exponential ran 1.31 us after the last q copy, as forecast. That the sets and the spread in the last full turn cost nothing was wrong: a_tail_late and a_best put them at 1.0 us on the last scale, and 0.6 of that reached the exponential.
- **Start of the attention.** 2.88 from the first exponential to the product with the values, not 2.4: -0.2 instead of -0.6. The clock is not the cause, since in a_warm it was 1.00 throughout and the distance is 2.88 too (301.64 - 298.76). The step that failed is that the third tile's scores were counted as ready. They are twelve matmuls for seven banks, and in a_warm TensorE stopped behind the seventh until an exponential had freed a bank:

```profile
296.75 1.70 PE L617 MATMUL ps<-arena 32*128 32x400 f32 x14
299.32 2.39 PE L617 MATMUL ps<-arena 32*128 32x400 f32 x10 [0.87 <-ACT arena L959]
301.64 0.88 PE L631 MATMUL ps<-arena 128*18 128x200 f32 x16
```

- **"From there TensorE is full as before."** This is the step that failed, and it makes the distance between 1169.4 and 1174.6: the four terms above measured -0.62 - 11.52 - 4.64 - 0.19 = -16.97, against -17.0 in the forecast. The forecast counted what each removed instruction cost in time and never asked what its absence does to the place of the code behind it. Two stalls, 0.73 and 2.94 us, and the low clock behind the second make most of the 5.3: without them, in a_fill64, the two distances are 21.41 and 19.71 us against 22.29 and 23.84, which is 5.0. The other 0.3 us (the kernel before has 21.14 from batch 0 to 1) have no cause here. With 64 instructions put back the kernel took 1170.3, inside the forecast's own range. Such a loss was in the list only as "a gain that is lost at the attention's start", at 0.02.
- **Luck.** That 1174.6 lies inside the wide range, by 0.2 us, is luck. The range was that wide for (a), (b) and (c), none of which took place in the profiled execution, and what did take place was in no term of it. It is in part luck too that the sum of the terms came out within 0.03: the group norm and the attention's start gave 0.4 less each, the loop 0.7 more.
- **Rivals.** (b) is false (0.62). (c) is false, but with only 0.24 us to spare. (d) is false: even two adds a group cost 0.3, by another way than I priced. (a) did not happen in the profiled execution: its clock rose at 270 and stayed at 1.00 till 294 ([rows 7] are the same views of before), with two projections in each 2.97 us and the rest of TensorE's work transposes. So it did not fall there although two fifths of TensorE's busy time were transposes (0.60 and 0.56 beside 0.84 and 0.86). Whether the rule of the Trainium skill that the prediction names holds here is left open, since the projections alone may have kept the clock up. But in four of the other kernels' profiles (a_tail_late, a_norm_dve, a_fill32, a_shallow) it fell to 0.50 again for 2 to 6 us between 274 and 281, and in two (a_gate_strided, a_pool_twice) it rose only at 279 and 274; a_tail_late's groups came 1.9 us later for it. Ahead of the four falls TensorE had worked 0.4 to 1.1 of the 3 us from 272 to 275, waiting for the first group's norm; in the changed kernel, where the clock stayed, it waited 2.56 us there too. So (a) can come in the first groups; from 282 on, till the last groups' drain, no profile shows it. Why it came in some executions and not in others, no run shows. Its price doesn't follow from its working either: 0.9 us a group is 5.4 from the third group on and 7.2 through all eight, not 2.6 and 5.0, so at worst 1176.6, beyond the wide range.

## What to carry to other kernels

When a change adds or removes instructions on an engine that later runs a long loop, look at the loop's entry and exit in the trace after for idle time marked "issue" beside an instruction packet, and move the code by a few dozen instructions before judging the change: here 64 gave 4.3 us, a third of its gain again, while 32 took away only a part and 191 cost more than they gave. Ask of a ring of several engines what each has to spare, since one moved instruction costs its full length where nothing is spare (VectorE) and nothing where there is room. Small instructions that wait for a late engine are best kept ahead of work that nobody needs yet.

## What the runs showed of the hardware

- TensorE stood 2.1 to 3.1 us behind a loop of some 640 us with nothing to wait for that the profile shows, and 0.7 at its entry; how many instructions stood ahead of the loop decided whether and where. Behind the 2.94 us the clock was 0.50 and ten passes took 1.49 us. That it stood for its own code is the likely reading.
- A semaphore increment on TensorE's queue took 0.156 us in a row of 191.
- The same matmul with 100 columns of weights took 0.38 us from memory in a row and 0.51 from a stride of 32 elements.
- A VectorE instruction over 4 elements with two inputs from memory took 0.46 instead of 0.16 us beside GpSimd's add.
- TensorE's granted clock fell again 3 to 4 us after its first rise: in four of fourteen profiles it was at 0.50 for 2 to 6 us between 274 and 281.
- ScalarE's instruction over 128 elements with two per-partition operands took 457 ns; with one, 367 [rows 6].
